# Latent keys and values of a decoder layer as stacked fp32r products

### What does this kernel compute?

```python
x = x + attn(layernorm(x), Wq, Wk, Wv, Wo)          # x: (4, 256, 256); 32 heads of 8, 8 kv heads
# cross attention, 16 heads of 16, causal
qp = layernorm(x) @ Wq.T
kv = ctx_512 @ Wkv_expand.T                         # ctx_512: (4, 256, 64), Wkv_expand: (512, 64)
k, v = split(kv, 2, axis=-1)
x = x + (softmax(mask(qh @ kh.T / sqrt(16))) @ vh) @ Wout.T
x = x + experts(layernorm(x))                       # 8 experts, top 2, and a shared one
```

### What does the change do?

The latent tensor is loaded twice, into partitions 0 to 63 and 64 to 127, from a hook at step 0. At step 5 ScalarE rounds all of it to fp32r (`latent_high`, in a part of `q_stack` that isn't used yet). At step 6 VectorE subtracts: the low parts of the weights go to partitions 0 to 63 of `wkv2`, the low parts of the context to `ctx_low` on partitions 64 to 127. At step 7 ScalarE copies the high parts of the weights to partitions 64 to 127 of `wkv2`, and the high parts of the context to all 128 partitions of `ctx_T`. Each product is then two fp32r matmuls: one over 128 rows (low by high, and high by high) and one over 64 rows (high by low). A wait keeps `q_stack`'s place until step 7's copies are done.

```diff
@@ -118,6 +118,7 @@
 }
 
 INIT_AT = 1
+LATENT_AT = (0, 5, 6, 7)
 
 
 FILL = {
@@ -146,6 +147,10 @@
         self.gates_at = {}
 
         self.hook(INIT_AT, "init")
+        self.hook(LATENT_AT[0], "latent")
+        self.hook(LATENT_AT[1], "latent_high")
+        self.late(LATENT_AT[2], "latent_low")
+        self.hook(LATENT_AT[3], "latent_stack")
         for b in range(1, B):
             self.add(*TURN_AT[b - 1], ("turn", 0, b))
             self.add(Q1_AT[b - 1], 1, ("q1", b))
@@ -262,11 +267,15 @@
         down = sb("down", [P, FC, E])
 
         NQKV = E + 2 * G1 * D1
+
+        with ExitStack() as early_use:
+            early_use.enter_context(nc.sbuf_tensor("ahead_of_latent", [P, KC * NQKV], F32))
+            latent_pairs = early_use.enter_context(nc.sbuf_tensor("latent_pairs", [P, T + 2 * E], F32R))
+            wkv2 = latent_pairs[:, 0:2 * E]
+            ctx_T = latent_pairs[:, 2 * E:2 * E + T]
         shared = sb("shared", [P, 5 * 512])
         wqkv = shared[:, 0:KC * NQKV].rearrange("p (c n) -> p c n", c=KC)
-        latent = shared[0:LAT, KC * NQKV:KC * NQKV + T + 2 * E]
-        wkv2 = latent[:, 0:2 * E]
-        ctx_T = latent[:, 2 * E:2 * E + T]
+        latent = shared[:, KC * NQKV:KC * NQKV + T + 2 * E]
         silu = shared[:, 0:2 * 512].rearrange("p (c n) -> p c n", c=2)
         hidden = shared[:, 2 * 512:4 * 512].rearrange("p (c n) -> p c n", c=2)
         mid = shared[:, 4 * 512:5 * 512]
@@ -291,6 +300,7 @@
 
         sb("heads_or_halves", [P, NPLACE * H2 * S])
         q_stack = sb("q_stack", [P, NPLACE, TILES, S], F32R)
+        latent_high = q_stack[:, NPLACE - 1, :, :].rearrange("p t s -> p (t s)")[:, 0:T + 2 * E]
         k_rep = sb("k_rep", [P, TILES, S], F32R)
         NPB = 2
         high = sb("high", [P, NPB, KC, S], F32R)
@@ -326,11 +336,16 @@
         top_f = sb("top_f", [P, 2, 2])
         gate0 = sb("gate0", [P, 2, NX])
         chosen = sb("chosen", [P, 2, 2, NX])
+        with nc.sbuf_tensor("ctx_second_halves", [P, T], F32R) as ctx_second:
+            ctx_low = ctx_second[LAT:P, :]
         gates_T = sb("gates_T", [NX, T])
         s_x = sems("x_loaded", B)
         s_wqkv = sem("wqkv_loaded")
         s_small = sem("small_weights_loaded")
         s_latent = sem("latent_loaded")
+        s_lathi = sem("latent_first_halves")
+        s_latlo = sem("latent_second_halves")
+        s_latst = sem("latent_halves_stacked")
         s_moe = sem("expert_weights_loaded")
         s_heads = sem("head_masks_made")
         s_rows = sems("gate_rows_stored", 2)
@@ -562,6 +577,9 @@
                 buf = dense_of[piece] % NPB
                 sp.wait_ge(s_high, split_of[piece] + 1)
                 place_free(a, b)
+                if (a, b) == (0, NPLACE - 1):
+
+                    sp.wait_ge(s_latst, 1)
                 for i, part in enumerate((high, high, low)):
                     if i == 2:
                         sp.wait_ge(*copied(*piece))
@@ -806,7 +824,6 @@
             for it in first:
                 copy_item(it)
                 if it[0] == "turn":
-                    act.dma_start(latent[:, :], w_latent).then_inc(s_latent, 16)
                     act.dma_start(w_small_s[:, :, :], w_small).then_inc(s_small, 16)
                 if it == ("q1", 0):
 
@@ -884,6 +901,17 @@
                             act.dma_start(down[:, DOWN_CUT:FC - 1, :], w_down[:, DOWN_CUT:FC - 1, :])\
                                .then_inc(s_moe, 16)
                             act.dma_start(down[LATE:LATE + FL, FC - 1, :], w_down_last).then_inc(s_moe, 16)
+                    if what == "latent":
+                        for half in range(2):
+                            act.dma_start(latent[LAT * half:LAT * half + LAT, :], w_latent).then_inc(s_latent, 16)
+                    if what == "latent_high":
+                        act.wait_ge(s_latent, 32)
+                        copy(latent_high, latent).then_inc(s_lathi, 1)
+                    if what == "latent_stack":
+
+                        act.wait_ge(s_latlo, 2)
+                        copy(wkv2[LAT:P, :], latent_high[LAT:P, 0:2 * E])
+                        copy(ctx_T, latent_high[:, 2 * E:2 * E + T]).then_inc(s_latst, 1)
                     if what == "norm":
 
                         a, b = arg
@@ -1051,6 +1079,13 @@
                             dve.wait_ge(*in_psum("neg", n - RUN))
                         link(dve.tensor_copy(hi, src))
                         dve.tensor_tensor(lo, src, hi.bitcast(F32), ALU.subtract).then_inc(s_neg, 1)
+                    if what == "latent_low":
+                        dve.wait_ge(s_lathi, 1)
+                        dve.tensor_tensor(wkv2[0:LAT, :], latent[0:LAT, 0:2 * E], latent_high[0:LAT, 0:2 * E].bitcast(F32),
+                                          ALU.subtract).then_inc(s_latlo, 1)
+                        dve.tensor_tensor(ctx_low, latent[LAT:P, 2 * E:2 * E + T],
+                                          latent_high[LAT:P, 2 * E:2 * E + T].bitcast(F32),
+                                          ALU.subtract).then_inc(s_latlo, 1)
                     if what == "scale":
                         a, b = arg
                         d, h, unit = DH[a], NH[a], B * a + b
@@ -1192,15 +1227,16 @@
                 elif kind == "k2":
                     b = it[1]
                     if b == 0:
-                        pe.wait_ge(s_latent, 16)
+                        pe.wait_ge(s_latst, 1)
                     for c in range(KC):
-                        last = mm(dst[:, S * c:S * c + S],
-                                  wkv2[:, c:E:KC], ctx_T[:, b * S:b * S + S])
+                        mm(dst[:, S * c:S * c + S], wkv2[:, c:E:KC], ctx_T[:, b * S:b * S + S], True, False)
+                        last = mm(dst[:, S * c:S * c + S], wkv2[LAT:P, c:E:KC], ctx_low[:, b * S:b * S + S], False, True)
                 elif kind == "v2":
                     b = it[1]
                     for h in range(2):
                         t = 2 * b + h
-                        last = mm(dst[:, E * h:E * h + E], ctx_T[:, P * t:P * t + P], wkv2[:, E:2 * E])
+                        mm(dst[:, E * h:E * h + E], ctx_T[:, P * t:P * t + P], wkv2[:, E:2 * E], True, False)
+                        last = mm(dst[:, E * h:E * h + E], ctx_low[:, P * t:P * t + P], wkv2[LAT:P, E:2 * E], False, True)
                 elif kind == "neg":
                     pe.wait_ge(s_neg, order["negmax"][it[1],] + 1)
                     last = pe.transpose(dst[:, 0:P], neg_pair[:, :, :, :].rearrange("p i u r -> p (i u r)").bitcast(F32),
```

### What does the profiler show before the change?

The page is one execution under the profiler, slowest core; times in us unless marked ns, Lnnn a source line. Parts: engine busy times, 40 slices in busy tenths (PEclk is TensorE's granted clock), DMA queues, the critical chain, the costliest instruction groups (busy, mean ns, idle before and its releaser), DMA issues.

```text
span 379.4 us, 6984 instructions
## 1 busy us (share of the span) xinstructions
PE 351.5 (93%) x2508; PEld 259.4 (68%) x2508; DVE 232.1 (61%) x498; ACT 205.4 (54%) x407; POOL 155.5 (41%) x232
## 2 busy tenths in 40 slices
PE   8788999998999999999998989869989979999995
PEld 8554655554666556667686767668878858888885
DVE  6376656648684785656656946575875753644443
ACT  1423656746576576586434777645446644455441
POOL 4230637326247237263334434223444444445531
PEclk9989999999999999999999999989999979999998
DMA  4617053256532363805146000005211002422001
GB/s 152 192 49 143 6 83 94 87 169 88 83 93 47 42 85 57 114 6 82 29 61 85 3 7 2 1 4 138 57 56 57 0 0 82 116 86 70 14 0 55
DMA packets 12753, 24.62 MB, mean 65 GB/s; under 512 B 1712, under 2 KB 4192, under 8 KB 12720
## 3 DMA queue, kind: packets, MB, share of 16 engines
q1 hardware_dynamic: 11328, 17.86, 24.4%
q10 hardware_dynamic: 1392, 6.32, 5.4%
HBM read 13.26 MB, written 1.08 MB: 38 GB/s over the span
## 4 chain that ended last, share of the span: by engine, by line
PE 72%; issue 11%; ACT 6%; DVE 5%; POOL 3%; DMA 1%; POOLq 0%; DVEq 0%; ACTq 0%
PE ps L1138 44%; PE ps L1144 17%; PE ps L1212 3%; PE ps L1159 2%; PE ps L1319 2%; DVE neg_row L1034 2%; PE ps L1167 2%; POOL up_half L702 1%; POOL down_half L712 1%; DMA q_stack<-neg_T 1%; PE ps L1218 1%; DVE neg_row L1037 1%; ACT neg_T L723 1%; DVE low L989 1%; ACT flat L723 1%
## 5 line engine op out<-in xcount | busy, mean ns | idle before, releaser
L689 POOL TENSOR_SCALAR_AFFINE_SELECT probs<-probs 128x512 f32<-128x512 f32 (+1 forms) x112 | 64.0, 581 | 103.0 <-ACT probs L833 80.6
L1144 PE MATMUL ps<-x_half,up_half 128*128 128x512 f32 (+1 forms) x300 | 76.6, 405 | 4.3 <-POOL up_half L702 4.2
L1138 PE MATMUL ps<-q_stack,k_heads 104*128 104x512 f32 (+2 forms) x224 | 67.1, 392 | 0.6 <-DMA q_stack<-neg_T 0.6
L1144 PEld LDWEIGHTS ps<-x_half,up_half 128*128 128x128 f32 (+1 forms) x300 | 56.1, 194 | 16.8 <-POOL up_half L702 5.5
L833 ACT ACTIVATE probs<-ps 128x1024 f32<-128x1024 f32 x48 | 49.2, 1026 | 28.8 <-PE ps L1138 28.7
L702 POOL TENSOR_TENSOR up_half<-up_s,up_half 128x512 fp32r<-128x512 f32 (+1 forms) x26 | 34.0, 1308 | 73.2 <-ACT up_half L723 73.2
L1138 PE MATMUL ps<-k_heads,q_stack 96*128 96x512 f32 (+1 forms) x160 | 61.6, 451 | 0.2
L1034 DVE TENSOR_REDUCE neg_row<-ps 128x4 f32<-128x1024 f32 x32 | 39.2, 1225 | 28.7 <-PE ps L1138 28.7
L667 POOL TENSOR_SCALAR k_heads<-k_rep,head_mask 104x256 fp32r<-104x256 f32 (+1 forms) x48 | 33.0, 705 | 36.9 <-DVE k_rep L983 26.5
L723 ACT CAST hid_half<-shared 128x512 fp32r<-128x512 f32 (+1 forms) x26 | 16.2, 621 | 54.3 <-DVE shared L1115 48.5
L1138 PE MATMUL ps<-probs,v 128*32 128x256 f32 (+1 forms) x768 | 41.2, 331 | 2.7 <-ACT flat L723 2.5
(11 more groups left out here) (111 smaller groups left out, 484.1 us busy)
## 6 DMA issues: line engine op xcount, KB each, us to landing
q_stack<-high SPq DMA_DIRECT2D x14, 256.0 KB, 4.9
up_s<-in_w_up ACTq DMA_DIRECT2D x4, 792.0 KB, 4.3
k_rep<-high SPq DMA_DIRECT2D x8, 256.0 KB, 5.7
k_rep<-gates_rows SPq DMA_DIRECT2D x8, 256.0 KB, 3.7
q_stack<-low SPq DMA_DIRECT2D x7, 256.0 KB, 5.9
down<-in_w_down ACTq DMA_DIRECT2D x2, 768.0 KB, 4.2
res<-in_x SPq DMA_DIRECT2D x4, 256.0 KB, 3.9
k_rep<-low SPq DMA_DIRECT2D x4, 256.0 KB, 6.1
```

The source lines that it names most:

```text
L689: pool.affine_select(out=blk, in_=blk, compare_op=ALU.is_ge, fill=0.0, base=0, pattern=[[0, 512 // width], [1, P]], channel_multiplier=-1)\
L1138: return pe.matmul(dst, lhsT, rhs, start=start, stop=stop)
L1144: last = pe.matmul(dst, a, b, start=start and k == 0, stop=stop and k == len(todo) - 1, **more)
```

### What were the times without the change?

| what | value |
|---|---|
| median of 3 runs | 380.0 us (377.98 to 381.06) |
| the profiled execution, its time and span | 381.2 us, 379.4 us |
| granted TensorE clock, mean | 0.978 |
| TensorE matmul busy | 351.5 us, 93% |
| VectorE busy | 232.1 us, 61% |
| ScalarE busy | 205.4 us, 54% |
| GpSimd busy | 155.5 us, 41% |

### What was predicted before the run?

The prediction took TensorE to bound the attention stage. From 380.0 us it took 3.5 us off for the k2 and v2 products and added 2.0 us for new ScalarE and VectorE work: 378.5 us, range 375.3 to 381.5 us.

### Did it help?

New time over old: 1.017, so slower.

The changed kernel takes 385.6 us (median of 4 runs, 384.85 to 386.9), the kernel before 380.3 us (median of 4 runs), so the medians are 5.3 us apart. The ratio of the two is 1.017 (95% interval 1.013 to 1.022). Now and then an execution of any of these kernels takes some us more at a lower mean granted clock; the ratios with their intervals leave such executions out, the medians keep them. The forecast was 378.5 us. The traced execution of the changed kernel took 385.3 us, with a span of 383.6 us.

What follows compares the result with a forecast made beforehand.

Steps and rivals of the forecast that it cites:

- the first term: k2 and v2 products in attention: 4.7 us saved over eight items, three quarters counted, 3.5 us.
- the second: Added ScalarE and VectorE work in steps 5 to 7: partly overlapping delays passed on to TensorE, 2.0 us lost.
- TensorE bounds the stage: Attention stage: most steps filled with matmuls; the chain that ended last runs on TensorE for 72% of the span.
- each k2 or v2 item falls from 1.07 us to 0.48 us: Eight k2 and v2 items: fp32r matmuls at 0.12 us each save 0.59 us an item, 4.7 us in all.
- the rounding copy on ScalarE delays the first exponential by 1.1 us: First ScalarE copy, 1536 columns, about 1.7 us, ahead of the exponential's table load with 0.56 us slack; exp slips 1.1 us.
- VectorE's subtractions take 2.0 us: VectorE subtracts 512 and 1024 columns, about 2.0 us, in a stretch where it waits 0.93 us for TensorE.
- the sum: Whole kernel: 380.0 us less 3.5 us for products plus 2.0 us for added work gives 378.5 us.
- the way to slower: Delays add up, a wait swallows most matmul gain, later steps keep the lag: about 382 us; over 1% slower, chance 0.06.
- the three delays in that sum: ScalarE and VectorE work in steps 5 to 7: 1.1, 1.3 and 1.2 us, added up instead of overlapping.

Runs made afterwards that it cites:

- the preparation alone: The changed kernel with all its loads, rounding copy, subtractions and stacking copies, but k2 and v2 products as before, on high parts alone; 384.6 us.

### Why was the forecast wrong?

The forecast was 378.5 us, 1.5 us faster; the kernel is 5.3 us slower than before. Nearly all of the loss arises in steps 6 to 9, at 38 to 54 us, where the new work of ScalarE and VectorE lies: 5.2 us, by the start of the same VectorE maximum in both traces. The main cause is one subtraction of 64 x 512 elements on VectorE, which takes 2.35 us because GpSimd's masks run at the same time, where it takes 0.67 us alone. It delays the maxima, TensorE waits 1.77 us for them, and then its clock falls to half for 6.8 us. With nearly all of the masks of the first two groups left out, and everything else as changed, the kernel took 381.4 us, which can't be told from the time before (ratio 1.004, 0.996 to 1.011).

The forecast took 3.5 us off for the products and added 2.0 us for the new work. In the traces the products cost 0.8 us and the new work 5.2 us. So the first term was off by 4.3 us and the second by 3.2 us; had only the new work been priced rightly, the forecast would still have missed.

Point by point:

- **That TensorE bounds the stage.** Right: whatever TensorE lost by step 9, it had still lost at the end of attention (with the preparation alone, 3.70 us behind the kernel before at 49 us and 3.71 us at 220 us).
- **That each k2 or v2 item falls from 1.07 us to 0.48 us, 4.7 us in all, of which 3.5 us would show.** This step failed, in sign. The price of 0.12 us a matmul came from the expert stage's down products, 288 of whose 312 matmuls have 128 rows, and the forecast gave all thirty-two new matmuls 128 rows, where sixteen have 64. The new pairs alternate between 128 and 64 rows and start 0.31 to 0.32 us apart, but for the first distance in four of the items: 1.14 to 1.28 us an item, 9.7 us for the eight where they took 8.5 us, and 0.76 us lost by the end of attention. With zeros added so that all have 128 rows, the distance is 0.12 us, an item takes 0.48 to 0.60 us, and the eight items gain 5.1 us against before, so nothing had to be held back for waits either. The price was that of another shape: the 0.19 us weight load no longer hides under the matmul before. The Trainium skill, page "TensorEngine Tiling (Array Packing)", section "Key Properties", says that changing the tiling mode, and not just the tile, drains TensorE; the same page lists 64-row tiles as another mode than 128 rows. The trace agrees, with 0.32 us with changes against 0.12 us without.
- **That the rounding copy on ScalarE delays the first exponential by 1.1 us.** The copy took 1.47 us (1.7 us estimated), and the exponential started 0.8 us later than before, with the kernel's lead of 0.39 us taken out. TensorE's matmuls of the next step started no later for it.
- **That VectorE's subtractions take 2.0 us, and that all the added work loses 2.0 us.** This step failed too. The durations of each instruction by itself were right: 0.67 and 1.22 us. Side by side with GpSimd the first took 2.35 us. With the masks of the first two groups cut down, all of the added work lost 1.2 us in steps 6 to 9, less than the forecast had; with them, 5.2 us. The Trainium skill, page "SBUF — State Buffer", section "SBUF: two separate sides", says that a VectorE instruction with two inputs in SBUF and a GpSimd instruction that reads SBUF take a shared pair of ports as an exclusive lock, the later one waiting. The trace agrees that one waits for the other, in either order: the first subtraction began with the first of three masks and finished only after the third (38.87 to 40.68 us), while the second, begun while GpSimd was idle, kept its 1.22 us, and the mask beside it took 1.06 us instead of 0.63 us. By that rule alone a wait ends with the first mask; the measured one lasted through three. The kernel before had the sign of it: a subtraction of 32 columns (the low part of the row maxima) that takes 0.19 us elsewhere took 0.65 us at 58.75 us, beside a mask of 0.64 us that had begun 0.03 us earlier.
- **What the sum left out: the clock.** A delay was priced at its own length. TensorE's idle time (1.77 us, and then 0.64 us) was followed by 6.8 us at 1.2 GHz. With transposes of no use in the place of the idle time, the clock stayed at 2.4 GHz, and 2.9 us came back (382.6 us in all).
- **That the delays might add up, as the way to slower, to 382 us.** The direction was the right one, the mechanism not: they did not add up, one of them was more than tripled and then paid a second time by the clock. The forecast gave all ways to slower by over 1% a chance of 0.06; two of the three delays in that sum, 1.3 and 1.2 us, have no working.

The loss of 5.2 us in steps 6 to 9 divides into 1.2 us for the added work, 1.2 us more for the time that GpSimd holds VectorE up (2.34 us with TensorE's wait filled by transposes, less 1.18 us with the masks cut down), and 2.9 us for the clock. The items lose 0.8 us. That is 6.0 us, less the 0.4 us lead that this execution had at 38 us: 5.6 us at the last maximum. The two traced spans differ by 4.2 us only, since the expert stages of the two executions differ in clock too; the medians differ by 5.3 us. The same subtractions and stacking copies two steps later cost nothing in steps 6 to 9.

### What carries over to other kernels?

Price a matmul by rows of a trace in which the neighbours have the heights that they will have: a pair of 128 and 64 rows can cost more than twice a pair of 128 and 128 (0.64 against 0.24 us here), and padding with zeros is then a gain. With the later place and the padding together, this change is a gain: 372.6 us against 379.8 us before on the same chip (ratio 0.985, 0.975 to 0.994). Before placing a VectorE instruction with two SBUF inputs, look at what GpSimd does in that stretch, not only at VectorE's idle time. And price a TensorE wait at its length plus the slow stretch that can follow it, and did not follow every wait here.

### What was not expected of the hardware?

- The weight load of an fp32r matmul (0.19 us for 128 columns) hides wholly between matmuls of 128 rows, also when each has other weights, and is not hidden where 128 and 64 rows alternate: 0.12 against 0.32 us. Not every change of height does this: with all matmuls of the items at 128 rows, the weight load of 128 rows at 97.71 us began 0.23 us ahead of its matmul, under one of 104 rows.
- A VectorE instruction that met three GpSimd masks one after the other was done only behind the third (2.35 us for 0.67 us of work). Which engine is held up is not fixed: with the masks cut to 8 columns, the same subtraction, begun at the same moment as the first mask, took 0.68 us and the mask 0.73 us instead of 0.19 us. What decides between two that begin together is not shown.
- TensorE's idle time alone does not tell whether the clock falls. In the changed kernel it sat idle for 1.57 us (26.06 to 27.64 us) and kept its full clock, before and behind; with the subtractions two steps later it was busy for 0.25 us in the 3 us from 309 to 312 us, and the clock stayed at 1.00 to 320 us. The 1.77 us at 41.57 us were followed by half clock, and with the preparation alone 1.78 us were too. One stretch of the changed kernel:

```profile
26.00:28.00 2.00, 0.43 (x4) 0.37 (x4) 1.97 (x3) 0.00 (x0) 0.00 (x0) 1.00 0.66 136
```

- The kernel before took 375.5 to 375.7 us in executions with a mean granted clock of 0.994 or 0.995, and 379.8 to 381.9 us with 0.981, on the same chip. A difference of 1% in this kernel can be no more than another stretch or two of half clock, so the change was placed by the start of the same instruction in both traces, more than by the medians.
